# Centring of y and the router's logits folded into the output projection; a group routed in two chunks

### What is the reference?

```python
x = x0 + attn(x0);  x = layernorm(x)            # eps 1e-5, T = 2048 tokens, D = 128
x = x + moe(x);     x = layernorm(x)

attn:  q, k, v = x @ Wq.T, x @ Wk.T, x @ Wv.T    # 16 heads of 8
       q, k = elu(q) + 1, elu(k) + 1
       kv = cumsum over tokens of k outer v;  den = q . cumsum of k
       out = ((q . kv) / max(den, 1e-6)) @ Wo.T

moe:   r = x * rsqrt(mean(x^2) + 1e-6) * rsqrt(128) * router_scale
       logits = r @ router_w                     # 8 experts
       top 2 of the logits; weights = probs / (sum of the two probs) * per_expert_scale
       for the two experts e:  (gelu(x @ Wg0[e].T) * (x @ Wg1[e].T)) @ Wl[e], times weight, summed
```

### What was edited?

A constant matrix, the identity less 1/128 in every place, with eight more columns for the router, takes the place of the identity in the projection to y. The output weights are multiplied by it once at the start, and the router's weights, centred in the same way, fill the eight columns. So y comes out centred, with the logits (still without the row's scale, which doesn't alter the choice) beside it. The mean, the shift, the transposes of z and the logit matmuls are gone. The sum of squares of a chunk is taken from PSUM as soon as its y is there. Variance and choice run in a group's first chunk, ranks and weights in its second, and half of a group's scatters go out in its third and fourth. x is read transposed only, all 16 chunks at the start into a buffer of their own. The diff, cut to its core:

```diff
-        negm = sb("negm", [P, CHUNKS])
...
-            sp.dma_start(xs[:, :, :], x.rearrange("(c p) d -> p c d", p=P)).then_inc(x_loaded, 16)
...
-            def load(g):
-                for j in range(GROUP):
-                    n = GROUP * g + j
-                    sp.wait_ge(qkv_done, n - GROUP + 1)
-                    sp.dma_start(xTs[:, j, :], xT[:, bass.ds(n * P, P)]).then_inc(xT_loaded[j], 16)
-            load(1)
+            load(GROUP, GROUP, 2 * GROUP)
...
+                if i == 0:
+                    load(GROUP + 1, 2 * GROUP, CHUNKS)
...
             def scatter(g, part=range(GROUP)):
                 pool.wait_ge(route_done, g + 1)
+                if is_last(g):
+                    pool.wait_ge(v_z_done, GROUP // 2)
+                    pool.wait_ge(z_done, CHUNKS - GROUP // 2)
+                else:
+                    pool.wait_ge(z_done, GROUP * (g + 1))
...
             def step(g, m, route):
                 low = GROUP * g + m - 4
                 w_parts = range(2 * low, 2 * low + 2) if 0 <= low < E // 2 else ()
-                if route == 0:
-                    if g >= 2:
-                        scatter(g - 2, (0,))
-                    roots(g - 1)
                 if exists(g, m + 2):
                     outer(g, m + 2)
                 if w_parts:
                     split_low(w_parts)
-                if route == 0 and g >= 2:
-                    scatter(g - 2, (1,))
-                if route == 2 and g >= 2:
-                    scatter(g - 2, (2, 3))
+                if route == 0:
+                    roots(g - 1)
+                    if g >= 2:
+                        scatter(g - 2, (2,))
+                if route == 1 and g >= 2:
+                    scatter(g - 2, (3,))
+                if route == 2:
+                    scatter(g - 1, (0,))
+                if route == 3:
+                    scatter(g - 1, (1,))
...
             last = GROUPS - 1
-            root_of_last(0)
-            scatter(last - 1, (0, 1))
-            root_of_last(1)
-            scatter(last - 1, (2, 3))
+            scatter(last - 1, (2,))
+            roots(last)
+            scatter(last - 1, (3,))
...
             def put_out(g, m):
                 n = GROUP * g + m
                 pe.wait_ge(oT_done, n + 1)
-                pe.matmul(y_ps, const("ident"), xs[:, at(n), :].rearrange("p c d -> p (c d)"),
-                          start=True, stop=False)
-                pe.matmul(y_ps, oT[:, m % 2, :], w_o[:, :], start=False, stop=True).then_inc(y_done, 1)
...
+                pe.matmul(y_ps, xTs[:, n, :], const("centre"), start=True, stop=False)
+                pe.matmul(y_ps, oT[:, m % 2, :], w_oc[:, :], start=False, stop=True).then_inc(y_done, 1)
+            def fold_router():
+                pe.wait_ge(c_loaded, 16)
+                pe.wait_ge(w_r_done, 1)
+                pe.matmul(fold_ps[:, 0:E], const("centre")[:, 0:D], w_r[:, :], start=True, stop=True)\
+                  .then_inc(folded, 1)
+            def fold_output():
+                pe.wait_ge(wr_loaded, 32)
+                pe.wait_ge(fold_used, 1)
+                pe.matmul(fold_ps, w_on[:, :], const("centre"), start=True, stop=True).then_inc(folded, 1)
...
             def ranks(g):
                 pe.wait_ge(ind_done, g + 1)
                 if g:
                     pe.wait_ge(rank_used, g)
-                to = rank_of(g)
+                n = CHUNKS if is_last(g) else GROUP * (g + 1) + 1
+                pe.wait_ge(y_used, n)
+                pe.wait_ge(ssq_done, n)
+                pe.wait_ge(oT_done, n)
+                to = rank_ps
...
             def step(g, m, route):
-                if route == 2:
-                    if exists(g, m - 1):
-                        prefix(g, m - 1)
-                    if exists(g, m + 3):
-                        project(g, m + 3)
-                    pe.wait_ge(qT_done, GROUP * g + m if exists(g, m - 1) else CHUNKS)
-                    turn_z(g - 1)
-                    state(g, m - 1)
-                    inter(g, m - 1)
-                    pe.wait_ge(y_used, GROUP * g + m - 2)
-                    logits(g - 1)
-                    pe.wait_ge(lgs_done, g)
-                    turn_o(g, m - 2)
-                    put_out(g, m - 2)
-                    return
...
                 if isinstance(g, int) and g == 0 and m == -1:
                     clear_state()
+                    fold_router()
+                if isinstance(g, int) and g == 0 and m == 0:
+                    fold_output()
+                if route == 1:
+                    ranks(g - 1)
                 if exists(g, m - 1):
                     prefix(g, m - 1)
                 if first:
                     project(g, m + 3)
-                if exists(g, m - 2):
+                if exists(g, m - 2) and route != 1:
+                    if isinstance(g, int) and g == 0 and m == 2:
+                        pe.wait_ge(fold_used, 2)
                     turn_o(g, m - 2)
                 if exists(g, m - 1):
                     state(g, m - 1)
-                if route == 3:
-                    ranks(g - 1)
-                elif exists(g, m - 1):
                     inter(g, m - 1)
                 if exists(g, m - 2):
-                    if isinstance(g, int) and g == 0 and m == 2:
-                        pe.wait_ge(set_up, 5)
-                        pe.wait_ge(wr_loaded, 32)
-                        pe.wait_ge(x_loaded, 16)
+                    if route == 1:
+                        pe.wait_ge(rank_used, g)
+                        turn_o(g, m - 2)
                     put_out(g, m - 2)
-                if route == 3 and exists(g, m - 1):
-                    pe.wait_ge(rank_used, g)
-                    inter(g, m - 1)
...
             def beside(k):
-                if k == 1:
-                    turn_last_z()
                 if k == 2:
-                    last_logits()
-                if k == 4:
                     ranks(last)
...
-                ac.activation(y[:, n % (2 * GROUP), :], y_ps, ACT.Identity,
-                              accum_out=ysum[:, n:n + 1]).then_inc(y_used, 1)
...
+                after(ac, ind_done, n // GROUP - 1)
+                ac.copy(y[:, n % (2 * GROUP), :], y_ps).then_inc(y_used, 1)
+                after(ac, ssq_done, n)
+                ac.activation(junk[:, :], y_ps[:, 0:D], ACT.Square,
+                              accum_out=ssq[:, n:n + 1]).then_inc(ssq_done, 1)
...
             def normalise(g, chunks=range(GROUP)):
-                ac.wait_ge(shift_done, g + 1)
...
                     c = GROUP * g + i
                     ac.activation(rows[:, c, :, 0:D],
-                                  y[:, c % (2 * GROUP), :].unsqueeze(1).to_broadcast([P, K, D]), ACT.Identity,
-                                  bias=shift[:, c:c + 1], scale=root[:, g, 0, i:i + 1]).then_inc(z_done, 1)
...
+                                  y[:, c % (2 * GROUP), 0:D].unsqueeze(1).to_broadcast([P, K, D]), ACT.Copy,
+                                  scale=root[:, g, 0, i:i + 1]).then_inc(z_done, 1)
+            def keep_router():
+                ac.wait_ge(folded, 1)
+                a, b = CONST["centre"]
+                ac.copy(C[:, b - E:b], fold_ps[:, 0:E]).then_inc(fold_used, 1)
+            def keep_output():
+                ac.wait_ge(folded, 2)
+                ac.copy(w_oc[:, :], fold_ps).then_inc(fold_used, 1)
             def exp_logits(g):
...
                         copy_oT(g, m - 2)
                     if exists(g, m + 3):
                         inputs(g, m + 3)
+                    exp_logits(g - 1)
                     normalise(g - 1)
-                elif route == 2:
-                    if exists(g, m - 1):
-                        copy_qT(g, m - 1)
-                    copy_zT(g - 1)
-                    if exists(g, m + 3):
-                        inputs(g, m + 3)
-                    copy_logits(g - 1)
-                    if exists(g, m - 2):
-                        copy_oT(g, m - 2)
                 else:
                     if exists(g, m + 3):
                         inputs(g, m + 3)
...
                         copy_qT(g, m - 1)
                     if exists(g, m - 2):
                         copy_oT(g, m - 2)
-                if route == 0:
-                    spread(g - 1)
-                if route == 3 and is_last(g):
-                    spread(g, (2,))
+                if isinstance(g, int) and g == 0 and m == -1:
+                    keep_router()
+                if isinstance(g, int) and g == 0 and m == 0:
+                    keep_output()
                 if exists(g, m - 2):
                     copy_y(g, m - 2)
-                if route == 2:
-                    if is_last(g):
-                        spread(g, (0, 1))
-                    exp_logits(g - 1)
-                if route == 3:
-                    if is_last(g):
-                        spread(g, (3,))
                 if isinstance(g, int) and g == 0 and m >= 2:
```

(206 more changed lines are left out.)

39 lines of the change are left out of this document (1 added, 38 removed).

### What did one profiled run look like?

How to read it: one execution, slowest core, us unless ns; L and a number is a source line. 1 busy time by engine, 2 the same in 40 slices (tenths; PEclk the granted TensorE clock), 3 DMA queues, 4 the chain that set the end, 5 groups by cost and what they waited for, 6 DMA issues and landing times.

```text
span 207.7 us, 3404 instructions
## 1 busy us (share of the span) xinstructions
PE 161.1 (78%) x780; PEld 114.9 (55%) x780; DVE 148.5 (72%) x517; ACT 92.0 (44%) x310; POOL 133.6 (64%) x120
## 2 busy tenths in 40 slices
PE   3688999876899858966757979998899999850840
PEld 0244675543656536544644857675688888730620
DVE  0567999999899997999946779754466666504660
ACT  2332655465324562254347534454466666400470
POOL 7484459749944598738605887777777777631850
PEclk9999999999589996999555799999999999996585
DMA  4849700000000000100141114574544411118541
GB/s 139 229 104 323 282 14 17 13 13 13 0 0 17 14 26 14 40 26 27 54 89 39 38 53 102 146 175 110 134 112 105 104 61 54 51 38 251 180 126 51
DMA packets 18626, 17.56 MB, mean 85 GB/s; under 512 B 2880, under 2 KB 16192, under 8 KB 18480
## 3 DMA queue, kind: packets, MB, share of 16 engines
q1 hardware_dynamic: 16304, 12.66, 22.2%
q0 software_dynamic: 2304, 4.69, 6.9%
HBM read 10.62 MB, written 6.73 MB: 84 GB/s over the span
## 4 chain that ended last, share of the span: by engine, by line
PE 33%; DVE 26%; issue 11%; DMA 10%; ACT 9%; SPq 7%; POOL 1%; DVEq 0%; POOLq 0%; ACTq 0%
DVE prod L988 7%; PE bank L736 6%; DVE num L995 4%; PE bank L558 3%; ACT rows L823 3%; PE bank L722 3%; ACT junk L815 3%; DMA zbuf<-pads 3%; PE bank L724 3%; PE bank L723 3%; PE bank L571 3%; DMA pl<-both 3%; PE bank L744 2%; PE bank L612 2%; DMA xTs<-in_xT 2%
## 5 line engine op out<-in xcount | busy, mean ns | idle before, releaser
L522 POOL DMA_INDIRECT both<-yout,zin x39 | 37.5, 962 | 12.8 <-issue 7.5
L460 POOL TENSOR_TENSOR kv<-v,qk 128x1152 f32<-128x1152 f32 x16 | 35.0, 2188 | 14.1 <-DVE qk L962 14.1
L479 POOL DMA_INDIRECT zbuf<-rows,slot x32 | 31.3, 978 | 12.7 <-issue 8.6
L571 PE MATMUL bank<-kv,C 128*128 128x432 f32 (+1 forms) x96 | 36.7, 523 | 0.0
L571 PEld LDWEIGHTS bank<-kv,C 128*128 128x128 f32 x96 | 18.6, 208 | 14.8 <-issue 13.7
L736 PE MATMUL bank<-w_l,actT 128*128 x156 | 24.9, 282 | 1.4 <-ACT actT L912 1.1
L736 PEld LDWEIGHTS bank<-w_l,actT 128*128 128x128 f32 x156 | 20.5, 190 | 9.5 <-issue 9.3
L988 DVE TENSOR_TENSOR prod<-bank,qk 128x432 f32<-128x432 f32 (+1 forms) x48 | 24.1, 546 | 0.7 <-PE bank L571 0.6
L1276 DVE COPY yout<-bank 128x128 f32<-128x128 f32 x39 | 11.3, 290 | 16.9 <-PE bank L736 16.8
L558 PE MATMUL bank<-w_qkv,xTs 128*128 128x384 f32 x32 | 17.2, 629 | 6.2 <-DMA xTs<-in_xT 4.6
L995 DVE TENSOR_REDUCE num<-prod 128x144 f32<-128x1152 f32 x16 | 21.6, 1352 | 0.5
(11 more groups left out here) (139 smaller groups left out, 326.1 us busy)
## 6 DMA issues: line engine op xcount, KB each, us to landing
zin<-zbuf SPq DMA_DIRECT2D x39, 65.0 KB, 2.0
w_g<-in_gate_w SPq DMA_DIRECT2D x4, 512.0 KB, 6.2
pl<-both SPq DMA_DIRECT2D x8, 256.0 KB, 5.3
xTs<-in_xT SPq DMA_DIRECT2D x16, 64.0 KB, 2.1
w_l<-in_lin_w SPq DMA_DIRECT2D x1, 1024.0 KB, 9.9
out<-pl SPq DMA_DIRECT2D x8, 128.0 KB, 1.8
both<-yout,zin POOLq DMA_INDIRECT x39, 2.3
zbuf<-pads SPq DMA_DIRECT2D x8, 65.0 KB, 2.4
```

The source lines that it names most:

```text
L460: pool.tensor_tensor(kv[:, s, :].rearrange("p (h e d) -> p h e d", e=HE, d=HD), a, b, ALU.mult).then_inc(kv_done, 1)
L479: pool.indirect_dma_start(zbuf, bass.IndirectOffsetOnAxis(ap=slot[:, g, r, j:j + 1].bitcast(U32), axis=0), rows[:, GROUP * g + j, r, :], N ...
L522: pool.indirect_dma_start(both, bass.IndirectOffsetOnAxis(ap=zin[:, b, D + 1:D + 2].bitcast(U32), axis=0), yout[:, b, :], None).then_inc(p ...
L571: pe.matmul(pre_ps[b][:, 0:c1 - c0], const("tri"), kv[:, s, c0:c1], start=True, stop=True)\
```

### What were the times without the change?

| what | before |
| --- | --- |
| time, median of 3 runs | 206.52 us (206.03 to 209.44) |
| span of the profiled execution | 207.7 us |
| TensorE busy | 161.1 us (78%), 780 matmuls |
| VectorE busy | 148.5 us (72%), 517 instructions |
| ScalarE busy | 92.0 us (44%), 310 instructions |
| GpSimd busy | 133.6 us (64%), 120 instructions |
| chain that ended last, by engine | TensorE 33%, VectorE 26%, issue 11%, DMA 10%, ScalarE 9%, SyncE's queue 7% |

### Faster or slower?

The edit cost 3.7% of the run time.

The change made the kernel slower: 213.64 us (median of 4, 213.51 to 214.6) against 207.69 us for the kernel before in the same comparison, a ratio of 1.037 (95% interval 1.032 to 1.042). The forecast was 200.5 us in a range of 194 to 207. Every ratio here is taken over a kernel's fast executions alone (those within 1.5% of its fastest), so it isn't the quotient of the two medians.

What follows compares the result with a forecast made beforehand. VectorE was taken to pace attention until about 108 us, with the expert tiles on TensorE behind it. 206.5 - 2.5 (freed places) - 3.0 (earlier rows) - 0.5 (earlier start) = 200.5 us, range 194 to 207.

Steps and rivals of the forecast that it cites:

- VectorE's wait for the ranks: Attention stage: ranks ahead of the next chunk's prefix product on TensorE make VectorE wait about 1.5 us per group.
- savings of 5 us that were to make attention level: Attention stage: fewer VectorE operations and an earlier start make up for the waits, 0.5 us over.
- a few small VectorE operations: Attention stage: four go per group, the shift with 374 ns the longest; under 1 us each for three groups.
- an earlier start: Attention stage: makes up for VectorE's waits of about 1.5 us per group, with 0.5 us over, a guess.
- the likeliest case: Whole kernel: 200.5 us, with attention taken as level; faster by over 2% had a chance of 0.65.
- 5.5 us back in the expert stage: Expert tiles on TensorE: 2.5 us and 3.0 us taken off the kernel's 206.5 us.
- freed places between the first tiles: Last group's routing: without eight logit matmuls, 44 matmuls remain in 10 us; of 3.0 us lost, 2.5 come back.
- earlier rows: Window 125 to 147: half of the third group's scatters go out about 4 us earlier, winning 3.0 us.
- The strongest other side: Attention stage: ranks hold back the prefix, exponential waits, 3.5 us a group; tiles return 3 us; 214 us; slower: 0.13.

### Why was the prediction wrong?

**The main cause.** The change puts a group's ranks on TensorE ahead of the next chunk's prefix product. The ranks wait for the choice of experts on VectorE, and the prefix product is what VectorE needs next. Put back behind the prefix product, with all else of the change kept, the kernel takes 203.4 us and not 213.6; the same move alone in the kernel before raises it from 207.5 to 215.3 us. So this one order costs 10 us, and without it the change would have been a small gain, 0.985 of the kernel before (0.975 to 0.995). The Trainium skill, page "TensorE: Matmul & The Clock Gate", section "Step-by-step: what each phase is for", says that the matmuls themselves stay in program order and that only weight loads are pulled ahead. The traces agree: the outer product was ready at 40.80 us, and the prefix product began at 47.16, behind the ranks.

**The step that failed: VectorE's wait for the ranks, put at about 1.5 us per group.** The mechanism was named, and its price was less than half. Measured are 2.27 + 0.83 + 0.35 = 3.45 us in the second group, 3.09 and 3.43 in the other two: 10.0 us and not 4.5. The estimate took the wait to be the first two of the six matmuls of a prefix product (two for each of three head groups), at 572 ns each, a mean over the whole kernel. Here TensorE had been idle 6.46 us and its granted clock had fallen: the six matmuls took 4.04 us, where they took 2.33 us in the run with the order put back (granted clock 1.00 from 39.8 to 42.2). So VectorE waited ahead of more than the first of the three head groups. Ahead of the matmuls the ranks themselves and a transpose took 0.98 us of TensorE (46.18 to 47.16).

**A second step failed: savings of 5 us that were to make attention level.** The prediction set against the 4.5 us a few small VectorE operations and an earlier start that it called a guess, and took attention as level or 0.5 us ahead. Without the 4.5 us its sum gives 196 us; with the order put back, 203.4 was measured. VectorE there still waits 4.1 us for prefix products and 3.7 us for the exponential, where it waited 0.6 us for prefix products before; the likeliest case had put these waits at nothing. In the trace they begin where TensorE stands (1.53 us in the second group) before it transposes o, until VectorE has copied the ranks out. That this is what eats the savings isn't shown by a run.

The first expert tile starts at 118.3 us, and at 109.7 in the profile before. The earlier start is small: VectorE's product of the fourth chunk starts at 28.56 us and not at 30.32, but at 29.01 in the kernel before with the ranks moved, which is the same up to there. So 0.5 to 1.8 us are won at that point. With the ranks put back the first tile starts at 108.3 us. That is 1.4 us ahead of the profile before; but at the fourth chunk the kernel before with the ranks moved, with the same code, is 1.3 us ahead of that profile too, so whether attention became any shorter stays open.

**5.5 us back in the expert stage: nearly right in size, not in its parts.** From the first tile to the last it takes 62.8 us and no longer 67.5 (67.6 in the kernel before with the ranks moved), 4.7 us less, and it keeps them with the order put back. The forecast had 2.5 us from freed places between the first tiles and 3.0 us from earlier rows. The eleventh tile starts 20.6 us behind the first and not 21.6, the twenty-third 39.1 us and not 43.8: 1.0 us is won among the first tiles and 3.7 us behind them. TensorE's 1.7 us of waiting for the tiles' rows are gone. That the earlier scatters did this is not shown by a run.

**The strongest other side was the outcome, in part by luck.** Ranks that hold back the prefix product and an exponential that waits behind copies, 3.5 us a group and 3 us back, gave 214 us; 213.6 was measured. It had a chance of 0.13 for want of a price: each link of it was readable in the diff, and the likeliest case priced the wait by a mean. But its 3.5 us a group stood for both waits, and the first alone took 3.1 to 3.5; the exponential added 3.3 us in all, and the tiles gave back 4.7 us and not 3, so errors in the sum cancelled. Taking the wait for the exponential away on ScalarE gains little: with its order changed the kernel took 212.1 us, and 204.2 against 203.4 us with the ranks put back as well. The wait moved to the prefix product.

### What carries over to other kernels?

Before an instruction is moved up in an engine's queue, ask whose result it waits for and who waits for what stands behind it; where both are the same engine, the move can add most of what is behind it to that engine's time (here 3.45 us of 4.04). Price such a wait by the time that the work takes just after an idle stretch, not by its mean over a busy one. A change that removes much work can lose by one such order: put the order back alone before the rest is given up.

### What was not expected?

After 6 us without a matmul, the six matmuls of a prefix product took 4.04 us at a granted clock of 0.51, against 2.33 us at 1.00; the wait on VectorE made itself larger in this way.

The chain that ended last can leave an engine that still sets the end: it went over to GpSimd's stores at 182.97 us, though VectorE took the last tile's result from TensorE at 186.98. With eight of 39 stores left out, the time fell only from 213.7 to 212.3 us.
